# Layer norms applied tile by tile on VectorE, with GpSimd left with the inverse roots

**Profiler page.** How to read it: one execution, slowest core, us unless ns; L and a number is a source line. 1 busy time by engine, 2 the same in 40 slices (tenths; PEclk the granted TensorE clock), 3 DMA queues, 4 the chain that set the end, 5 groups by cost and what they waited for, 6 DMA issues and landing times.

```text
span 712.4 us, 11719 instructions
## 1 busy us (share of the span) xinstructions
PE 672.6 (94%) x3860; PEld 585.6 (82%) x3860; DVE 511.5 (72%) x1241; ACT 325.8 (46%) x715; POOL 80.6 (11%) x64
## 2 busy tenths in 40 slices
PE   7989999799999999999999999999999999999975
PEld 7768888688898889988999899888988988978434
DVE  6867675767478766877677767877687568687675
ACT  5326345434444544543544454453544454532925
POOL 1030021022102030113002300212010002010000
PEclk9999999899999999999999999999999999999997
DMA  8730000000000100000000100010000000002308
GB/s 313 220 77 1 1 1 1 0 1 1 1 0 1 60 1 1 1 31 31 0 0 0 59 0 0 0 59 0 1 2 0 2 1 1 1 1 92 144 0 236
DMA packets 25561, 23.95 MB, mean 34 GB/s; under 512 B 2224, under 2 KB 19504, under 8 KB 25520
## 3 DMA queue, kind: packets, MB, share of 16 engines
q1 hardware_dynamic: 23360, 22.81, 9.8%
q10 hardware_dynamic: 2160, 0.61, 0.4%
HBM read 15.03 MB, written 8.39 MB: 33 GB/s over the span
## 4 chain that ended last, share of the span: by engine, by line
issue 56%; PE 24%; DVE 10%; POOL 5%; ACT 2%; DMA 1%; SPq 0%; POOLq 0%; DVEq 0%; ACTq 0%
PE bank L909 4%; PE bank L911 3%; PE bank L910 3%; PE bank L986 3%; PE bank L971 3%; PE bank L972 3%; POOL norm L347 2%; PE bank L937 2%; POOL rstd L408 2%; DMA xa<-adj_t_dram 1%; ACT cell_tanh L482 1%; DVE rec L693 1%; PE bank L964 1%; DVE cell L682 1%; ACT gate L477 1%
## 5 line engine op out<-in xcount | busy, mean ns | idle before, releaser
L477 ACT ACTIVATE gate<-bank,bias 128x258 f32<-128x258 f32 (+1 forms) x392 | 171.5, 504 | 205.9 <-PE bank L911 205.1
L909 PE MATMUL bank<-state_hi,wih_hi 128*128 128x258 f32 (+1 forms) x392 | 122.4, 312 | 8.7 <-DVE state_lo L590 5.1
L910 PE MATMUL bank<-state_lo,wih_hi 128*128 128x258 f32 (+1 forms) x392 | 118.3, 302 | 0.0
L911 PE MATMUL bank<-state_hi,wih_lo 128*128 128x258 f32 (+1 forms) x392 | 118.2, 302 | 0.0
L971 PE MATMUL bank<-adj_hi,y_hi 128*128 128x512 f32 x256 | 101.5, 397 | 0.4 <-DVE y_hi L588 0.4
L972 PE MATMUL bank<-adj_lo,y_hi 128*128 128x512 f32 x256 | 101.0, 394 | 0.0
L693 DVE TENSOR_TENSOR rec<-gate,cell_tanh 128x258 f32<-128x258 f32 (+1 forms) x104 | 56.2, 540 | 54.5 <-ACT cell_tanh L482 54.5
L909 PEld LDWEIGHTS bank<-state_hi,wih_hi 128*128 128x128 f32 x392 | 74.6, 190 | 13.9 <-DVE state_lo L590 6.0
L482 ACT ACTIVATE cell_tanh<-cell 128x258 f32<-128x258 f32 (+1 forms) x112 | 50.5, 451 | 76.6 <-DVE cell L682 55.7
L910 PEld LDWEIGHTS bank<-state_lo,wih_hi 128*128 128x128 f32 x392 | 74.9, 191 | 2.9 <-issue 0.2
L911 PEld LDWEIGHTS bank<-state_hi,wih_lo 128*128 128x128 f32 x392 | 74.6, 190 | 0.0
(11 more groups left out here) (157 smaller groups left out, 1233.7 us busy)
## 6 DMA issues: line engine op xcount, KB each, us to landing
hidden_scratch<-hb SPq DMA_DIRECT2D x16, 256.0 KB, 2.0
hidden<-hidden_scratch SPq DMA_DIRECT2D x4, 1024.0 KB, 9.0
out_dram<-xa SPq DMA_DIRECT2D x16, 256.0 KB, 3.2
xa<-adj_t_dram SPq DMA_DIRECT2D x7, 512.0 KB, 8.8
xa<-x_dram SPq DMA_DIRECT2D x7, 512.0 KB, 7.2
xa<-x_dram SPq DMA_DIRECT2D x2, 256.0 KB, 3.6
h<-adj_t_dram SPq DMA_DIRECT2D x1, 512.0 KB, 11.2
whh_first_stage<-whh_t_dram SPq DMA_DIRECT2D x2, 256.0 KB, 11.3
```

The lines of the kernel that those rows point to most:

```text
L477: act.activation(gate[:, q, st.own], gate_ps[q][:, 0:n], ACT.Tanh if q == CELL else ACT.Sigmoid, bias=bias[:, (st.p - 1) * GATES + q:(st.p ...
L909: pe.matmul(bank, a_hi, b_hi, start=first, stop=False)
L910: pe.matmul(bank, a_hi, b_lo, start=False, stop=False)
L911: return pe.matmul(bank, a_lo, b_hi, start=False, stop=last)
```

**Old kernel.**

| | before |
|---|---|
| median of 3 runs | 714.21 us (713.06 to 714.45) |
| profiled execution | 714.32 us, span 712.4 us |
| PE busy | 672.6 us (94%), 3860 matmuls |
| DVE busy | 511.5 us (72%), 1241 instructions |
| ACT busy | 325.8 us (46%), 715 instructions |
| POOL busy | 80.6 us (11%), 64 instructions |
| granted TensorE clock, mean | 0.987 of full speed |

**Reference program.**

```python
def _layernorm(x, axis=-1, eps=1e-05):
    m = jnp.mean(x, axis=axis, keepdims=True)
    v = jnp.var(x, axis=axis, keepdims=True)
    return (x - m) / jnp.sqrt(v + eps)

h = jnp.maximum(_layernorm(x), 0.0)
x = x + L0(h, adj)   # two graph convolutions, then windowed LSTMs for window lengths 1 to 4
h = jnp.maximum(_layernorm(x), 0.0)
x = x + L1(h, adj)   # degree-scaled aggregation, linear, batch norm, relu, linear, batch norm
return x
```

**Modification.** GpSimd only adds epsilon and takes the inverse root, for every norm. DVE subtracts the mean and multiplies by the factor in one `tensor_scalar` instruction a tile of 128x128, with both as one value a partition. For the first norm the factor is the inverse root, and DVE does this at k = 11, behind that step's states (at k = 9 in the first period, directly behind the moments). For the second norm the factor is the inverse root times `dinv`; the ReLU moves into the rounding to the high part and into the subtraction for the low part. For the last graph's second norm epsilon is added on GpSimd too. The semaphore of the centred values goes.

```diff
@@ -283,9 +283,9 @@
         deg_step, rowsum_ps, dinv_diag, dinv_ps, dinv_ready = (
             sem("deg_step"), sem("rowsum_ps"), sem("dinv_diag"), sem("dinv_ps"), sem("dinv_ready"))
 
-        ln_stats, ln_moments, ln_veps, ln_rstd, ln_centred = (
+        ln_stats, ln_moments, ln_veps, ln_rstd = (
             [sem(f"{name}{which}") for which in range(2)]
-            for name in ("ln_stats", "ln_moments", "ln_veps", "ln_rstd", "ln_centred"))
+            for name in ("ln_stats", "ln_moments", "ln_veps", "ln_rstd"))
         ln_done = sem("ln_done")
         w1_hi_set, w1_split = sem("w1_hi_set"), sem("w1_split")
         ln_scaled, norm_t, feat0 = sem("ln_scaled"), sem("norm_t"), sem("feat0")
@@ -331,28 +331,6 @@
             for j in range(B - 1, B + 2):
                 one(j)
 
-        def normalise_head(eng, g, which):
-
-            eng.wait_ge(ln_moments[which], g.count(1, 1))
-            eng.tensor_tensor(veps[:, which, :], moments[:, which, :, 1], eps[:, :], ALU.add).then_inc(ln_veps[which], 1)
-
-
-            if which == 0:
-                wait_past(eng, norm_t, g.count(NC, 0))
-                wait_past(eng, f_lo_set, g.count(1, -2))
-            else:
-                wait_past(eng, norm_t, at_most(g.count(NC, 3 * NC), B * NC))
-                wait_past(eng, f_lo_set, g.count(1, 0))
-            mean = moments[:, which, :, 0].unsqueeze(2).broadcast_to([P, NT, D])
-            eng.tensor_tensor(norm[:, :, :], xa[:, g.index, :, :], mean, ALU.subtract).then_inc(ln_centred[which], 1)
-
-        def normalise_tail(eng, g):
-
-            eng.wait_ge(ln_rstd[0], g.count(1, 1))
-            eng.wait_ge(ln_centred[0], g.count(1, 1))
-            scale = rstd[:, 0, :].unsqueeze(2).broadcast_to([P, NT, D])
-            eng.tensor_tensor(norm[:, :, :], norm[:, :, :], scale, ALU.mult).then_inc(ln_done, 1)
-
         block = ctx.enter_context(nc.Block())
 
         @block.sync
@@ -402,34 +380,28 @@
             pool.memset(h2[:, T:TW], 0.0).then_inc(consts_set, 1)
             pool.wait_ge(consts_set, CONSTS_SET)
 
-            def root(g, which):
-
-                pool.wait_ge(ln_veps[which], g.count(1, 1))
-                pool.tensor_tensor(rstd[:, which, :], veps[:, which, :], minus_half[:, :], ALU.pow).then_inc(ln_rstd[which], 1)
-
-            def layernorm(g, which):
-                normalise_head(pool, g, which)
-                root(g, which)
-                if which == 0:
-                    normalise_tail(pool, g)
-
-            root(Graph(0), 0)
+            def root(g, which, tiles, part=1):
+                pool.wait_ge(ln_moments[which], g.count(1, part))
+                pool.tensor_tensor(veps[:, which, tiles], moments[:, which, tiles, 1], eps[:, tiles],
+                                   ALU.add).then_inc(ln_veps[which], 1)
+                pool.wait_ge(ln_veps[which], g.count(1, part))
+                pool.tensor_tensor(rstd[:, which, tiles], veps[:, which, tiles], minus_half[:, tiles],
+                                   ALU.pow).then_inc(ln_rstd[which], 1)
+
+            root(Graph(0), 0, slice(0, NT))
 
             def stage(coming, front, lstm, ended, back, late):
                 if front is not None and front.loop is None and front.base == 1:
-
                     pool.wait_ge(deg_step, NT + 5)
                     pool.tensor_tensor(dinv[:, :], deg[:, 2, :], minus_half[:, :], ALU.pow).then_inc(dinv_diag, 1)
                 if ended is not None:
                     if ended.loop is None and ended.base == B - 1:
                         for c in range(NC):
-                            pool.wait_ge(ln_veps[1], ended.count(1, c + 1))
-                            pool.tensor_tensor(rstd[:, 1, c * TPC:(c + 1) * TPC], veps[:, 1, c * TPC:(c + 1) * TPC],
-                                               minus_half[:, 0:TPC], ALU.pow).then_inc(ln_rstd[1], 1)
+                            root(ended, 1, slice(c * TPC, (c + 1) * TPC), c + 1)
                     else:
-                        layernorm(ended, 1)
+                        root(ended, 1, slice(0, NT))
                 if coming is not None:
-                    layernorm(coming, 0)
+                    root(coming, 0, slice(0, NT))
             periods(pool, stage)
 
             for which in range(2):
@@ -604,12 +576,23 @@
                     ins = dve.bn_stats(stats[:, which, n, :], xa[:, g.index, n, :])
                 ins.then_inc(ln_stats[which], 1)
                 dve.wait_ge(ln_stats[which], g.count(1, 1))
-                wait_past(dve, ln_centred[which], g.count(1, 0))
                 fence(5 + 2 * which)
                 for n in range(NT):
                     ins = dve.bn_aggr(moments[:, which, n, :], stats[:, which, n, :])
                 ins.then_inc(ln_moments[which], 1)
 
+            def normalise(g, which, tiles, factor):
+
+                for n in range(tiles.start, tiles.stop):
+                    ins = dve.tensor_scalar(norm[:, n, :], xa[:, g.index, n, :], moments[:, which, n, 0:1],
+                                            factor[:, n:n + 1], ALU.subtract, ALU.mult)
+                return ins
+
+            def first_norm(g):
+                dve.wait_ge(ln_rstd[0], g.count(1, 1))
+                wait_past(dve, norm_t, g.count(NC, 0))
+                normalise(g, 0, slice(0, NT), rstd[:, 0, :]).then_inc(ln_done, 1)
+
             def split_adjacency(tiles):
                 for n in tiles:
                     dve.wait_ge(adj_hi_ready, n + 1)
@@ -617,8 +600,7 @@
 
             dve.wait_ge(consts_set, CONSTS_SET)
             ln_moments_of(Graph(0), 0, arriving=x_first_in)
-            normalise_head(dve, Graph(0), 0)
-            normalise_tail(dve, Graph(0))
+            first_norm(Graph(0))
             split_adjacency(range(EARLY_TILES))
             tiles = spread[:, :].rearrange("p (n d) -> p n d", d=P)
 
@@ -727,29 +709,25 @@
 
             def features(g, tiles, part):
 
-                n = tiles.stop - tiles.start
                 dve.wait_ge(ln_rstd[1], g.count(1, part))
                 dve.tensor_tensor(scale[:, tiles], rstd[:, 1, tiles], dinv[:, tiles], ALU.mult).then_inc(ln_scaled, 1)
                 dve.wait_ge(ln_scaled, g.count(1, part))
-                dve.wait_ge(ln_centred[1], g.count(1, part))
-                dve.scalar_tensor_tensor(out=norm[:, tiles, :], in0=norm[:, tiles, :], scalar=0.0,
-                                         in1=scale[:, tiles].unsqueeze(2).broadcast_to([P, n, D]),
-                                         op0=ALU.max, op1=ALU.mult).then_inc(f_scaled, 1)
+                wait_past(dve, norm_t, at_most(g.count(NC, 3 * NC), B * NC))
+                normalise(g, 1, tiles, scale).then_inc(f_scaled, 1)
                 dve.wait_ge(f_scaled, g.count(1, part))
                 wait_past(dve, agg_done, g.count(NC, 0))
-                dve.tensor_copy(f_hi[:, tiles, :], norm[:, tiles, :]).then_inc(f_hi_set, 1)
+                dve.tensor_scalar(f_hi[:, tiles, :], norm[:, tiles, :], 0.0, None, ALU.max).then_inc(f_hi_set, 1)
 
             def features_lo(g, tiles, part):
                 dve.wait_ge(f_hi_set, g.count(1, part))
-                dve.tensor_tensor(f_lo[:, tiles, :], norm[:, tiles, :], f_hi[:, tiles, :].bitcast(F32),
-                                  ALU.subtract).then_inc(f_lo_set, 1)
-
-            def last_centred(g, c):
-
+                dve.scalar_tensor_tensor(out=f_lo[:, tiles, :], in0=norm[:, tiles, :], scalar=0.0,
+                                         in1=f_hi[:, tiles, :].bitcast(F32), op0=ALU.max,
+                                         op1=ALU.subtract).then_inc(f_lo_set, 1)
+
+            def last_moments(g, c):
                 tiles = slice(c * TPC, (c + 1) * TPC)
                 dve.wait_ge(x1_ready, g.count(NC, c + 1))
                 dve.wait_ge(ln_moments[1], g.count(1, 0))
-                dve.wait_ge(ln_centred[1], g.count(1, 0))
                 for n in range(c * TPC, (c + 1) * TPC):
                     ins = dve.bn_stats(stats[:, 1, n, :], xa[:, g.index, n, :])
                 ins.then_inc(ln_stats[1], 1)
@@ -757,21 +735,15 @@
                 for n in range(c * TPC, (c + 1) * TPC):
                     ins = dve.bn_aggr(moments[:, 1, n, :], stats[:, 1, n, :])
                 ins.then_inc(ln_moments[1], 1)
-                dve.wait_ge(ln_moments[1], g.count(1, c + 1))
-                dve.tensor_tensor(veps[:, 1, tiles], moments[:, 1, tiles, 1], eps[:, tiles], ALU.add).then_inc(ln_veps[1], 1)
-                dve.wait_ge(f_lo_set, g.count(1, 0))
-                dve.tensor_tensor(norm[:, tiles, :], xa[:, g.index, tiles, :],
-                                  moments[:, 1, tiles, 0].unsqueeze(2).broadcast_to([P, TPC, D]),
-                                  ALU.subtract).then_inc(ln_centred[1], 1)
 
             def last_features(g, late):
 
                 first, second = slice(0, TPC), slice(TPC, NT)
                 residual(g, 0)
-                last_centred(g, 0)
+                last_moments(g, 0)
```

(4 more changed lines are left out.)

**Predicted.** TensorE was taken to bound the kernel, so DVE or GpSimd savings count only where it waits. Terms -4.2 (loop), +0.8 (start) and +0.4 (last graph) sum to -3.0 us: 711.2 us, range 708.8 to 714.2.

**Outcome.** Faster: a run takes 0.69% less time than it did.

The changed kernel takes 709.42 us, median of six runs (708.02 to 711.38), against 714.33 us for the kernel before in the same comparison. The ratio is 0.9931, 95% interval 0.9916 to 0.9947: faster by 4.9 us.

What follows compares the result with a forecast made beforehand.

Steps and rivals of the forecast that it cites:

- 4.2 us back in the loop: In the loop, DVE no longer held up by GpSimd's three large instructions a period, regaining most of TensorE's waits: -4.2 us.
- 0.8 at the start: End of first period: DVE waits for GpSimd and normalises, about 4.0 us later; splits return perhaps 3.2 us: +0.8 us.
- 0.4 at the end: Last graph: epsilon on GpSimd and four small instructions in place of one add cost about 0.4 us.
- the first norm's multiplication: In the loop, GpSimd's 1.97 us multiplication beside a DVE rounding of 1.87 us; TensorE then idle 1.02 us.
- 4.3 us in six places: TensorE's summed waits over the run for the recurrent state's low part; some 4 us expected back.
- two splits of 2.98 us should take half: End of first period: weight splits, without GpSimd's large instructions beside them, get perhaps 3.2 us back.
- The estimate from a statistics instruction: DVE's small norm instructions: 0.2 us a tile, as in a row of seven, so 1.6 us a norm.
- The strongest rival of the forecast: Instructions of 0.35 us a tile delay each period's next LSTM step and the weight splits: about 716 us; slower had 0.11.

**Why the prediction was right, and where its sum was off.**

**What was measured.** The change made the kernel 4.9 us faster (714.33 to 709.42 us). The forecast was 711.2 us, with 708.8 to 714.2 as its range; direction and, for the first norm, mechanism were right; the gain was put at 3.0 us (4.2 us back in the loop, less 0.8 at the start and 0.4 at the end).

**The main cause.** GpSimd's large elementwise instructions over 128x1024 elements, three a period, in the loop each held up one DVE instruction until they had ended, and DVE's instructions there lie on the LSTM's path to TensorE. A rounding of 0.30 us took 1.87 us beside GpSimd's multiplication, and TensorE then stood idle for 1.02 us. With these instructions gone a loop period fell from 76.7 to 75.0 us, and from the second graph's norm to the sixth graph's residual 7.5 us went. That for the first norm it was contention and not the longer chain of results is shown by adding two GpSimd instructions of that size whose output nothing reads: DVE instructions of 0.43 us grew to 1.94 and 1.55 us, TensorE's idle time came back, and the kernel took 721.9 us. The Trainium skill, "SBUF — State Buffer", section "Who interferes with whom", says that DVE and GpSimd share a pair of ports, for which a DVE instruction with two inputs in SBUF, or in a mode that uses both of its ports, contends with a GpSimd instruction that reads SBUF: the one that issues first holds the pair for all its length and the other waits fully. The trace agrees for the large instructions (in the loop the held ones end 0.15 to 0.37 us after GpSimd's). By that rule alone the inverse root, which also reads SBUF and ran for 1.90 us, should have held DVE too; here it held nothing (0.34 and 0.52 us for the two DVE instructions beside it, as without it), so the length of a GpSimd instruction does not by itself say how long it holds DVE.

**Which norm it was.** The prediction named the first norm's multiplication alone. With the first norm alone given back to GpSimd the kernel took 715.9 us, 6.4 us more than the changed one; with the second norm alone given back, 711.5 us, 2.0 us more. So most of the gain is from the first norm, whose two GpSimd instructions were not told apart, and the prediction, which gave the second norm's subtraction no term, missed what this run puts at 2.0 us (1.2 us by TensorE's start times, below).

**The step that undersized the gain.** The prediction took the idle time shown before TensorE (4.3 us in six places) as what the waits cost, and put the gain there at 4.2 us. From the second graph's norm to the sixth graph's residual the traces differ by 7.5 us. Two things were missed. First, the six waits moved TensorE's start times by 6.1 us. At the one of 1.02 us:

```profile
330.88 0.28 PE L910 MATMUL bank<-state_lo,wih_hi 128*128 128x258 f32 x1
331.01 0.28 PE L911 MATMUL bank<-state_hi,wih_lo 128*128 128x258 f32 x1
332.31 0.39 PE L909 MATMUL bank<-rec_hi,whh_hi 128*128 128x258 f32 x1 [1.02 <-DVE rec_lo L590]
332.53 0.28 PE L910 MATMUL bank<-rec_lo,whh_hi 128*128 128x258 f32 x1
```

Matmuls start 0.12 us apart here but their records last 0.28 us, so they overlap. From one start to the next 1.30 us pass across the wait, and 0.22 us behind it: the loss is 1.3 us, and 0.3 of it does not show as idle time. Second, the second norm delayed DVE's queue in four periods. Its features began 1.9 us earlier after the change: 1.2 us of that is the product that GpSimd's subtraction had held, 0.6 us a wait of DVE for the root that stood behind that subtraction, so here the longer chain has a part, and no run separates the two. The next step's low part had come about 0.5 us late, and TensorE lost 0.31 us a period, 1.2 us in all, with hardly any idle time on the page (a matmul of 0.42 instead of 0.32 us, idle 0.04 us).

**The start.** That DVE would wait for the root and normalise before it splits the weights, at a cost of 0.8 us to TensorE, was right in kind, and the number came out partly by luck. TensorE's wait for the last split grew from 1.84 to 2.62 us, by 0.78 us. But the norm took 2.14 us and not 1.6, the wait for GpSimd was 2.04 us and not 2.37, and the splits took 5.1 instead of 8.5 us, 3.4 us back where 3.2 was assumed. The reason given, that two splits of 2.98 us should take half, accounts for 1.7 us of this; as much came from the sum of the biases, which had taken 1.88 us beside GpSimd's subtraction and takes 0.17 us without it. In the profiled execution TensorE was granted a low clock behind that wait, which cost 1.6 us more and was in no term. Moving this one norm behind the splits, nothing else, gave 705.8 us: 3.6 us faster than the changed kernel.

**The price of a norm.** The record of one `tensor_scalar` of 128x128 with two values a partition spans 0.344 us, but in a row one starts every 0.26 us, and eight take 2.14 us, 0.27 us each. The estimate from a statistics instruction, 0.2 us each, was low. In the loop this cost TensorE nothing, since DVE waits for gates there.

**The end.** The forecast was +0.4 us, for the last graph's epsilon on GpSimd and its four small instructions; the last graphs took 0.8 us longer. That named step cost 0.15 us: TensorE's wait for the last graph's features grew from 1.03 to 1.18 us. The rest was in no term: 0.68 us is a new wait of TensorE for a low part of the state, in a period without convolutions, where the second norm stands between two LSTM steps on DVE and takes 2.15 us where the one instruction over all tiles took 1.22 us. With the second norm alone given back this wait is absent.

**How it adds up.** From the traces, without the late input and the low clock, the change gives -7.5 us in the loop, +0.85 at the first row sums, +0.2 at the first norm and +0.8 at the end: an estimate of -5.7 us, and -4.1 us with the low clock. The measured -4.9 us lies between; how many of the timed executions had the low clock is not known.

**The strongest rival of the forecast**, that small instructions of 0.35 us would delay each LSTM step and make a norm 2.8 us, did not come: the record of one is that long, 0.344 us, but in a row they overlap, and the slack in the loop took them.

**What to carry to other kernels.**

A second engine that has time left need not be free help: look at what the other engine's instructions take beside it, by the mean of the same instruction with and without it, and move the work if the held engine lies on the path. Judge what a wait costs by comparing the start times of the same instructions in two traces, since the idle time shown can be less than the loss (4.3 against 6.1 us here). Where an engine now does what another did before, place it behind the work that others wait for: the order of one instruction group was worth 3.6 us here, next to 4.9 us for the whole change.

**What the runs showed of the hardware that was not expected.**

GpSimd's inverse root over 128x8 elements takes 1.64 us by itself and does not hold up DVE, but DVE can hold up the root. Where it begins while DVE is still in an instruction with two inputs, it ends 1.49 to 1.50 us after that instruction, in all 38 such cases of the six traces, and so lasts 1.72 to 2.49 us. Two of them: the first norm of the kernel before, and the second graph's first norm in the kernel that applies it behind the splits.

```profile
6.85 1.22 DVE L347 TENSOR_TENSOR norm<-xa,moments 128x1024 f32<-128x1024 f32 x1
7.08 2.49 POOL L408 TENSOR_TENSOR rstd<-veps,minus_half 128x8 f32<-128x8 f32 x1 [5.88 <-DVE veps L337]
```

```profile
37.71 0.42 DVE L562 TENSOR_TENSOR w_lo<-hb,w_hi 128x256 fp32r<-128x256 f32 x1
37.86 1.77 POOL L388 TENSOR_TENSOR rstd<-veps,minus_half 128x8 f32<-128x8 f32 x1
```

So the 1.8 to 2.2 us that the other norms' roots over eight tiles take in the kernel before are the root and a wait for a DVE instruction, mostly the one that GpSimd's large instruction had held.

After an idle time of TensorE at the first row sums, the granted clock fell in some executions and not in others with the same wait. The changed kernel and the one with the unread GpSimd instructions both waited 2.62 us; the stretch from 45 to 55 us (us; PE, PEld, DVE, ACT, POOL busy; granted clock; DMA share, GB/s), first the changed kernel, then the other:

```profile
45.00:55.00 10.00, 7.80 (x33) 6.38 (x33) 4.29 (x10) 2.15 (x5) 0.00 (x0) 0.83 0.00 0
```

```profile
45.00:55.00 10.00, 6.97 (x38) 6.00 (x39) 4.28 (x10) 3.79 (x6) 0.00 (x0) 1.00 0.00 0
```

With the first norm given back the clock in this stretch was 0.83 behind a wait of 1.85 us, while the kernel before kept 1.00 behind 1.84 us. With the second norm given back it was 0.83 behind 2.62 us. What decides it stays open; matmuls of 0.39 us took 0.63 us there, and the first period was 1.6 us longer where it fell (39.21 against 37.64 us in the two kernels shown).
